# Routing weights spread with 128-row instead of 24-row and 12-row matmuls in a two-layer mixture-of-experts kernel

### Which function is being tuned?

```python
wdense = jnp.einsum('btke,btk->bte', sel, tv)
h = jax.nn.gelu(jnp.einsum('btd,edh->beth', xn2, w1) + b1[None, :, None, :])
eo = jnp.einsum('beth,ehd->betd', h, w2) + b2[None, :, None, :]
ff = jnp.einsum('bte,betd->btd', wdense, eo)
...
scores = jnp.where(mask, probs, 0.0).astype(hidden_states.dtype)
for e in range(E):
    g = jnp.einsum('bsh,ih->bsi', hidden_states, gate_w[e])
    u = jnp.einsum('bsh,ih->bsi', hidden_states, up_w[e])
    y = jnp.einsum('bsi,hi->bsh', jax.nn.silu(g) * u, down_w[e])
    out = out + scores[..., e:e + 1] * y
```

### Which lines change?

The matrices of ones (esel1, esel2) and the routing weights (wT, wT2) become operands of 128 partitions. The added rows of the 0/1 matrices are zero. In the second loop wT2 is filled with zeros once by GpSimd; in the first loop wT is a plane of the transposed mask, whose other rows meet zeros. Since wT no longer shares a buffer with kq_u, ScalarE's wait for the splits of the next batch ahead of that copy is dropped.

```diff
-        esel1 = sb("esel1", [3 * E1, E1, P], BF16)
+        esel1 = sb("esel1", [P, E1, P], BF16)
...
-        wT = kq_u[0:3 * E1, 0, :].bitcast(BF16)[:, 0:T]
+        wT = badT[:, 0, :]
...
-        esel2 = sb("esel2", [3 * E2, N2, P], BF16)
+        esel2 = sb("esel2", [P, N2, P], BF16)
...
-        wT2 = sb("wT2", [3 * E2, 2, T], BF16)
+        wT2 = sb("wT2", [P, 2, T], BF16)
...
-            sp.dma_start(esel1[:, :, :], cexp[0:3 * E1, 0:E1 * P].rearrange("p (e n) -> p e n", e=E1))\
+            sp.dma_start(esel1[:, :, :], cexp[:, 0:E1 * P].rearrange("p (e n) -> p e n", e=E1))\
...
-            sp.dma_start(esel2[:, :, :], cexp[0:3 * E2, E1 * P:].rearrange("p (e n) -> p e n", e=N2))\
+            sp.dma_start(esel2[:, :, :], cexp[:, E1 * P:].rearrange("p (e n) -> p e n", e=N2))\
...
+            nc.gpsimd.memset(wT2[:, :, :], 0.0).then_inc(wT2_zero.sem, 1)
...
-                        if ahead:
-                            act.wait_ge(split_done.sem, split_done.at(b + 1, NSPLIT))
                         act.wait_ge(wT_ps.sem, wT_ps.at(b, 1))
-                        nc.scalar.copy(wT, M0b[0:3 * E1, 0:T]).then_inc(wT_ready.sem, 1)
+                        nc.scalar.copy(wT[0:3 * E1], M0b[0:3 * E1, 0:T]).then_inc(wT_ready.sem, 1)
...
+            act.wait_ge(wT2_zero.sem, 1)
...
-                nc.scalar.copy(wT2[:, par, :], V1b[0:3 * E2, 0:T]).then_inc(wT2_ready.sem, 1)
+                nc.scalar.copy(wT2[0:3 * E2, par, :], V1b[0:3 * E2, 0:T]).then_inc(wT2_ready.sem, 1)
...
-    spread = np.zeros((3 * E2, E1 * P + N2 * P), np.float32)
+    spread = np.zeros((P, E1 * P + N2 * P), np.float32)
```

More of the change, by code:

```diff
@@ L144, in build @@
             sig("consts2_in"), sig("staged2_used"), sig("weights2_hi"), sig("weights2_lo"))
+        wT2_zero = sig("wT2_zero")
         weights2_in = [sig("weights2_in0"), sig("weights2_in1"), sig("weights2_in2")]
```

### What does the profiler show before the change?

The page is one execution under the profiler, slowest core; times in us unless marked ns, Lnnn a source line. Parts: engine busy times, 40 slices in busy tenths (PEclk is TensorE's granted clock), DMA queues, the critical chain, the costliest instruction groups (busy, mean ns, idle before and its releaser), DMA issues.

```text
span 1781.3 us, 23223 instructions
## 1 busy us (share of the span) xinstructions
PE 1522.5 (85%) x7240; PEld 944.3 (53%) x7280; DVE 1265.5 (71%) x2670; ACT 870.1 (49%) x1486; POOL 691.8 (39%) x645
## 2 busy tenths in 40 slices
PE   3469888978987987988888898797499999999997
PEld 2244564554464455455446446445366666666665
DVE  5977877778777886776878786523667767777674
ACT  3223654663483474465357347246344455445443
POOL 3022353262253244325226325324345444544444
PEclk8579999989998998998999999898699999999999
DMA  3000000000000000000000002000000000000000
GB/s 129 1 1 1 1 1 1 1 1 0 0 0 1 0 0 1 0 0 1 0 0 0 1 1 94 0 1 1 3 1 7 6 1 6 6 1 6 6 7 6
DMA packets 4475, 13.03 MB, mean 7 GB/s; under 512 B 892, under 2 KB 1548, under 8 KB 3748
## 3 DMA queue, kind: packets, MB, share of 16 engines
q1 hardware_dynamic: 4388, 12.08, 1.8%
HBM read 9.99 MB, written 2.10 MB: 7 GB/s over the span
## 4 chain that ended last, share of the span: by engine, by line
PE 57%; DVE 16%; issue 13%; POOL 8%; ACT 4%; DMA 1%; SPq 0%; DVEq 0%; POOLq 0%; ACTq 0%
PE V L1240 8%; PE S L1106 6%; PE S L1108 5%; PE S L1107 5%; PE V L1106 4%; PE S L1227 4%; DVE nm L795 4%; PE S L1228 4%; PE S L1201 3%; POOL h_lo L383 3%; POOL q_m L349 3%; PE S L1200 3%; PE V L1108 3%; PE V L1107 3%; PE M L1448 2%
## 5 line engine op out<-in xcount | busy, mean ns | idle before, releaser
L416 POOL TENSOR_TENSOR h_lo<-hs_sb,h_hi 128x512 fp32r<-128x512 f32 x168 | 218.0, 1298 | 269.6 <-ACT h_hi L622 263.4
L485 ACT ACTIVATE scratch<-S 128x1024 f32<-128x1024 f32 (+3 forms) x256 | 178.6, 704 | 275.0 <-PE S L1228 271.1
L795 DVE TENSOR_REDUCE nm<-S 128x2 f32<-128x256 f32 (+3 forms) x256 | 202.3, 821 | 71.0 <-PE S L1201 57.7
L346 POOL TENSOR_TENSOR q_m<-q_g,sm 128x512 fp32r<-128x512 f32 x64 | 71.5, 1118 | 452.3 <-DVE q_g L788 245.7
L1045 DVE TENSOR_TENSOR gu_sb<-sg_sb,S 128x512 f32<-128x512 f32 x168 | 115.0, 684 | 131.1 <-PE S L1108 89.1
L1201 PE MATMUL S<-k_g,q_m 128*128 128x384 f32 (+3 forms) x512 | 199.3, 475 | 5.8 <-DVE nm L795 5.8
L1228 PE MATMUL S<-q_m,k_g 128*128 128x256 f32 (+3 forms) x512 | 187.9, 430 | 10.7 <-POOL q_m L349 10.7
L383 POOL TENSOR_TENSOR h_lo<-scratch,h_hi 128x512 fp32r<-128x512 f32 x128 | 168.3, 1323 | 71.4 <-ACT scratch L534 68.3
L1200 PE MATMUL S<-bad,nbig 128*128 128x128 bf16 (+3 forms) x488 | 157.0, 334 | 41.6 <-DVE nm L795 27.2
L614 ACT ACTIVATE sg_sb<-S 128x512 f32<-128x512 f32 x168 | 100.3, 597 | 169.0 <-PE S L1108 166.7
L1240 PE MATMUL V<-scratch,v_aug 128*32 128x512 f32 (+3 forms) x1024 | 171.7, 445 | 0.0
(11 more groups left out here) (246 smaller groups left out, 3490.4 us busy)
## 6 DMA issues: line engine op xcount, KB each, us to landing
x_all<-in_x SPq DMA_DIRECT2D x8, 256.0 KB, 2.5
scratch<-in_w SPq DMA_DIRECT2D x2, 1024.0 KB, 6.5
out<-yout SPq DMA_DIRECT2D x8, 256.0 KB, 2.0
stage<-in_gate SPq DMA_DIRECT2D x1, 1344.0 KB, 5.6
stage<-in_up SPq DMA_DIRECT2D x1, 1344.0 KB, 8.5
stage<-in_down SPq DMA_DIRECT2D x1, 1344.0 KB, 11.3
scratch<-in_proj SPq DMA_DIRECT2D x1, 898.0 KB, 4.9
tri<-in_cmask SPq DMA_DIRECT2D x1, 128.0 KB
```

The source lines that it names most:

```text
L416: nc.gpsimd.tensor_tensor(h2_lo[:, r, :], hs_sb[:, r, :], h2_hi[:, r, :].bitcast(F32), ALU.subtract).then_inc(lo2_ready.sem, 1)
L485: nc.scalar.activation(probs[:, e % 4, :, 0:w], S[:, 2 * p:2 * p + 2, 0:w], ACT.Exp, scale=SCALE)\
L795: nc.vector.tensor_reduce(nm[:, g, i, 2 * p:2 * p + 2], S[:, 2 * p:2 * p + 2, 0:n_i], AX.X, ALU.max, negate=True).then_inc(max_done.sem, 1)
```

### How long did it take before?

| what | before |
|---|---|
| median time of 3 runs | 1783.89 us (1781.58 to 1784.07) |
| span of the profiled execution | 1781.3 us |
| PE, PEld, DVE, ACT, POOL busy | 1522.5, 944.3, 1265.5, 870.1, 691.8 us |
| second loop, first to last spread (L1448) | 1284.1 to 1767.6 us, 168 spreads |
| weight load of a spread, 24x128 bf16 (L1448) | median 91 ns |
| weight load of a down product, 128x128 (L1106) | median 186 ns, in most groups 186 to 188 |
| spreads of the first loop (L1327, 12 rows) | 4 per batch, 1.9 us apart; the steps around one are 0.33, 0.32 and 0.33 us |
| VectorE, first product (L1045) of block 13 and of block 16 of a batch | start at 1450.20 and at 1458.71 us |
| PE idle for h_lo of GpSimd (L383), first loop | 64.5 us |
| esel2 constant between the loops | 126 KB, issued when the first loop has ended |

### Did it help?

The kernel now needs 1.6% less time.

The kernel takes 1753.99 us (median of four runs, 1751.46 to 1756.71) against 1783.73 us before in the same runs: ratio 0.9838, 95% interval 0.9824 to 0.9852, 29.7 us faster. The execution that was profiled has a span of 1754.9 us; it was the slowest of the four.

A forecast was written before the change was run, and what follows sets the result against it. The prediction took the matrix engine to set the pace of the second loop, busy 60.59 of 61 us per batch. Its terms summed as 1783.9 - 50 + 12 - 5 = 1741 us, range 1730 to 1760.

The forecast's parts named there:

- the forecast's main step: Second loop: 128-row spreads cost no more than neighbouring matmuls, freeing 168 x 0.30 = 50 us.
- the exposed loads: Second loop: weight loads of 91 and 188 ns around each 24-row spread seem not hidden, costing 0.30 us per spread.
- the bf16 type: Rival at the spreads: type change keeps loads exposed, nothing saved, about 4 us added, 1788 us; chance of slower 0.03.
- VectorE's lumps of routing work: Second loop, blocks 13 to 16: bunched vector work adds 1.7 us of new waits per batch, 12 us in all.
- the first loop gains 5 us: First loop: 32 spreads pay 9.6 us in all; POOL's subtractions bound part of that stage, so 5 us counted.
- the larger constant and the zero fill between the loops: Between the loops: 672 KB against 126 and the fill fall ahead of work ending later; nothing counted.

### Why was the prediction right about the gain and wrong about two smaller terms?

The main cause of the outcome: in the second loop, 168 matmuls with 24 rows stood among 128-row matmuls, and the weight loads on both sides of each were not hidden. With 128 rows they are: the load for the matmul behind the spread began 0.31 us after the spread's start before, and begins with it now. The three steps around such a spread (a matmul that copies a routing weight to all partitions) fell from 0.99 to 0.70 us, and the second loop from 500.07 to 465.26 us. With the second loop's operands alone changed the kernel took 1747.76 us against 1783.29, all of the gain and more; with 64 rows there instead of 128 it took 1783.83 us, and the steps were 0.98 us.

The forecast was 1741 us (1730 to 1760), 43 us less than before; the kernel takes 1753.99, 29.7 less. In the profiled executions, 26.4 us apart, the second loop is 34.8 us shorter where 50 - 12 = 38 was forecast, the first loop 2.3 us longer where it was to be 5 shorter, and the stretch between them 6.1 us longer where nothing was counted. So the forecast's main step holds, and every miss lies on the same side. Point by point:

- That the exposed loads cost 0.30 us per spread, and that the row count and not the bf16 type makes them so: right. The type did not change, and the cost went. Whether it is the difference to the neighbours or any count under 128 that costs, and why the engine then loads late, stays open. The sum was forecast as 50 us. The steps into all spreads, out of them, and from the first to the second matmul of every product of the loop sum to 258.4 us before and 211.0 us after: 47.5 us freed.
- That VectorE's lumps of routing work give about 12 us of it back: right in kind and size. The loop kept 34.8 of the 47.5 us, so 12.7 us came back. PE's wait for the routing weights grew from 2.5 to 9.1 us and a new one of 3.5 us for the gated product came up, 10.1 us together; the waits for the output of the batch before grew by 3.3 us. The last batch, which has no next batch to prepare, went from 50.0 to 45.3 us (from the output transposes of the batch before it to its own); a batch in the middle went only from 61.7 to about 58 us. When the routing transposes were moved one block later, the wait moved with them (12.3 us at the products) and the kernel took 1760.24 us.
- That the first loop gains 5 us: wrong. With its edits alone the kernel took 1781.68 us against 1783.29, an interval that includes no change. A block with a spread was 1.90 us on PE, and is 1.85 us on average with the edits, with 1.64 and 1.97 us in turn. ScalarE's two gelus and copy for a block take 1.65 us back to back, and in every second block the two engines wait for each other, so that most of the freed 0.3 us became a wait for ScalarE's copy (8.6 us before, 14.5 after). PE's wait for GpSimd stayed at 23.6 us. In the last batch the stretch from its transposes to its first spread even took 18.0 us instead of 16.4, as 17 matmuls instead of 9 ran at the lower clock level, 1.2 GHz (granted clock 0.62 in that stretch, where it was 0.69). All six traces with the edits show it (18.0 to 18.3 us), and neither of the two without; why the lower level lasts longer there is not shown.
- That the larger constant and the zero fill between the loops count for nothing: the transfer does (672 KB landed in 3.9 us, and no engine waited for it), but the stretch does not. It took 36.62 us instead of 30.55 in the profiled execution, because a subtraction of 136 columns on VectorE (ra_lo), for which PE waits, was held up 5.6 us by a long one on GpSimd. With that subtraction put first the stretch was 29.7 us and the kernel took 1751.44 us, a difference to the full change that is not clear of noise.

Open is how often this wait occurs. With the zero fill ahead of GpSimd's subtraction and ra_lo behind VectorE's long subtraction gate_lo, ra_lo took 5.93 us in two profiled executions (the full change, and 64 rows) and 0.28 us in two others (the second loop's operands alone, and the routing transposes one block later), although GpSimd's subtraction started 1.0 us after gate_lo in all four. With no fill ahead it took 0.29 us in all three traces. In all eight traces GpSimd's subtraction ends 5.7 us after the last VectorE subtraction that went ahead of it: after gate_lo in the two long cases and with ra_lo put first, and after ra_lo in the other five. So GpSimd's subtraction is itself held up until gate_lo ends, and it and ra_lo are both waiting at that moment; what decides which goes first is not shown. The 64-row kernel's ten times spread over 8.6 us, those of the kernel before over 3.4, which would fit a wait that comes in some executions only.

The full change lies 6.2 us above the second loop's change alone by the medians, and 10.4 us in the profiled executions. Of the 10.4 us the stretch between the loops makes 5.7 (36.62 against 30.96), the first loop 4.3, the last batch's 1.6 among them, and the second loop less than 0.5. How much of the 6.2 us each of them makes is not shown.

The Trainium skill, "TensorE: Matmul & The Clock Gate", section "Why this matters for your kernels", says that a single matmul with K=32 (K is the number of rows) takes the same time as one with K=128. The profile's durations agree (385 ns with 24 rows, 390 ns with 128), but the starts do not: between 128-row neighbours the matmul with fewer rows costs 0.30 us more, and that measurement decides here.

### What carries over to other kernels?

Read the cost of a matmul from the distance of starts, over it and its successor, and not from its own duration; where a matmul with fewer rows stands between full ones and PE sets the pace, fill it up with zero rows to the same count (in a stream of 128-row matmuls, 64 rows were no better than 24). Then ask which engine is next: here VectorE's bunched work took back a quarter of what was freed, and in the first loop, where PE already waited for ScalarE and GpSimd, nothing was left. In a short hand-over, look which small VectorE instruction can be caught behind a long GpSimd one, and put the small one first: here that wait was as long as the cost of 19 spreads (5.6 us against 0.3), in those executions that had it. Putting it first shortened the stretch from 36.6 to 29.7 us in the trace, but the kernel's time by only 2.6 us, which is not clear of noise.

### What did the runs show of the hardware that was not expected?

A 136-column subtraction on VectorE was held up 5.6 us by a GpSimd subtraction whose record had started 1.9 us earlier, in the profiled executions of two kernels and not of two others with the same order of instructions there. GpSimd's subtraction is held up too: in every trace it ends 5.7 us after the last VectorE subtraction that went ahead of it, whenever its own record starts.

How long PE ran at its lower clock level differed between kernels whose waits were alike. With the routing transposes one block later PE waited no longer in sum (12.3 against 12.6 us), but 34 more matmuls ran in steps of 0.43 instead of 0.23 us; the loop was 11.5 us longer, of which these account for 6.8. That the place of the waits did this is not shown: with the zero fill moved behind GpSimd's subtraction, PE's waits were nearly those of the full change, and yet 40 matmuls instead of 27 ran at the lower level.
